# A state-space layer with a mixture of experts: groups turned at the head of a batch, GpSimd's first values tied to the second scan, the squares' maximum placed later, uneven loads of x, list values fetched for three singles

## The chip, the cores and the metric

The kernel runs on one core of a Trainium2 chip, in one launch. The metric is device time in microseconds (us). A core has five engines, each with its own instruction queue, that meet only through semaphores: TensorE (PE, its weight loads PEld), VectorE (DVE), ScalarE (ACT), GpSimd (POOL) and SyncE (SP), which here only issues DMAs. On-chip memory is SBUF, 128 partitions wide, and PSUM, eight banks of 512 float32 values in each partition, which TensorE writes.

## The reference

The input x has 16 sequences of 512 tokens of 128 values. After a layer norm, two branches are added to x:

```
xn   = layernorm(x)
Bm   = xn @ W_B + b_B ;  Cm = xn @ W_C + b_C
dt   = softplus((xn @ W_dt1 + b_dt1) @ W_dt2 + b_dt2)
phi  = cumsum(omega * dt, over the tokens)
real = cumsum(Bm * xn * cos(phi)) ;  imag = cumsum(Bm * xn * sin(phi))
y    = (Cm * (real * cos(phi) + imag * sin(phi))) @ W_out + b_out + D * xn

probs = softmax(xn @ Wg + bg), only the 2 largest of 8 kept, normalised
f    = sum over experts e of probs[e] * (gelu(xn @ W1[e] + b1[e]) @ W2[e] + b2[e])
out  = x + y + f
```

The experts have 512 hidden values; only the two chosen experts of a token count.

## The kernel before, in words

*Prologue.* SyncE loads x in four equal parts of 4 sequences (batches); VectorE's `moments(k)` forms the statistics of a part, GpSimd the inverse roots (`inverse_root`), VectorE and ScalarE the normalised rows (`norm`, `norm_part`), and TensorE turns them and forms the gate's logits. VectorE then finds the two experts of each token and its class (one of 28 pairs of experts); TensorE counts the classes (L426, L430), a scan (L821) and sums give each token its place `pos` in the order by class. In between, at L818, VectorE takes the maximum of the sums of squares of the weights, which ScalarE forms (`square`); GpSimd spreads it over the partitions (L328), and the scales of the float16 weights come from it. `row_gates` (L837) ends the rows.

*Scatter.* GpSimd writes the rows in their new order to `sorted_rows` in DRAM, 64 indirect DMAs (L338), one after another.

*Phase.* Meanwhile ScalarE (`softplus`, `whole_turns`) and VectorE (`total`, `to_turns`, `to_phase`) form the phase of the 16 batches. The two inputs of the sum lie in a ring of `EARLY` = 5 places.

*Recurrence.* For each batch b, ScalarE forms sine and cosine (`waves`), VectorE `recall(b)`: two products (L952, L953), a scan (L956), the result of the batch before (L976), the second scan (L960), two products, the next batch's content (L945, which reads PSUM) and a sum. TensorE forms per batch the products with W_B and W_C of the next batch (`write_part`, L468, `read_part`, L472) and `project` of the batch before (L458, L462), ScalarE copies the result (`keep_result`, L656), and GpSimd adds it to the output in DRAM by a DMA (`add_result`, L345). There are four places for results.

*Groups.* After the scatter, the sorted rows come back in 16 groups of 512 tokens (SyncE, L285, three places `xs`). A group is turned by TensorE (`turn_group`, L478), copied as float16 by ScalarE (`high`, L660), its remainder formed by VectorE (`keep_goes`, L986, L988, `low`, L982), and GpSimd forms the first value of the sum over experts, row times D (`start_mixed`, L351). `groups_at(b)` gives the groups that run with batch b: one with each of the batches 6 to 10, two with each of 11 to 15 and one with the last step. On every engine they come last in the batch (on GpSimd ahead of the result). The load of group g waits until g-3 has been turned, copied and multiplied.

*Items.* 91 items follow: 27 singles (one tile of 128 tokens and one expert, both read from a list that the kernel has computed, `single`) and 64 full ones (256 tokens). `layer1` and `layer2` run on TensorE, `gelu` and `hidden_high` on ScalarE, `hidden` and `mix` on VectorE. The values of a single are fetched into registers by `loaded` on each engine that needs them; TensorE fetches the next item's values halfway through `layer1`. When the units of a pair are complete, GpSimd adds them to their tokens' rows of the output by indirect DMAs (L370), 64 in all.

Each engine's program is written out in order; nothing reorders it afterwards.

Of the kernel before, what the change touches and what calls it, by code (L numbers as in the profile page):

```python
# [15 lines left out]
P = 128  # L16
# [8 lines left out]
SPL = B // LOADS  # L25
# [13 lines left out]
EARLY = 5  # L39
ACT_TILES = 2  # L40
# [25 lines left out]
def program(nc, x, W_B, b_B, W_C, b_C, W_dt1, b_dt1, W_dt2, b_dt2, omega, D_skip, W_out, b_out,  # L66
            W1, b1, W2, b2, Wg, bg, out):
    with ExitStack() as ctx:
# [56 lines left out]
        minus_half = sb("minus_half", [P, T // LOADS])  # L125
# [34 lines left out]
        single = sb("single", [P, N_SINGLE, 4], I32)  # L160
# [43 lines left out]
        before_res = flat(acc[:])[:, XR * QUAD * ROW:XR * QUAD * ROW + 2 * EARLY * SEQ].rearrange(  # L204
            "p (b v n) -> p b v n", v=2, n=SEQ)
        rel, soft = ([before_res[:, b % EARLY, v] for b in range(B)] for v in (0, 1))
# [51 lines left out]
        def _(sp):  # L258

            for i in range(LOADS):  # L260
                sp.dma_start(acc[:, i * SPL * TPB:(i + 1) * SPL * TPB, :].rearrange("p (b j) d -> p b j d", j=TPB),
                             x_seq[:, i * SPL:(i + 1) * SPL]).then_inc(x_in[i], 16)
            for i in range(LOADS):
                sp.wait_ge(x_in[i], 16)
                sp.dma_start(out_seq[:, i * SPL:(i + 1) * SPL],
                             acc[:, i * SPL * TPB:(i + 1) * SPL * TPB, :].rearrange("p (b j) d -> p b (j d)", j=TPB)
                             ).then_inc(x_out, 16)
# [24 lines left out]
        def _(pool):  # L292
# [21 lines left out]
            def inverse_root(k):  # L314
                ts = slice(k * T // LOADS, (k + 1) * T // LOADS)
                pool.wait_ge(var_done, k + 1)
                G.tensor_tensor(rstd[:, ts], vare[:, ts], minus_half[:], ALU.pow).then_inc(rstd_done, 1)
# [58 lines left out]
        def _(pe):  # L376
# [106 lines left out]
            for b in range(B + 1):  # L483
# [5 lines left out]
                for g in groups_at(b):  # L489
                    turn_group(g)  # L490
# [32 lines left out]
            pe.wait_ge(res_done, B)  # L523
# [14 lines left out]
            for n in range(N_ITEMS + 2):  # L538
                if n < N_ITEMS:
# [5 lines left out]
        def _(act):  # L545
# [70 lines left out]
            for i in range(PIECES):  # L616
                square(i)
# [455 lines left out]
```

## Time and profile before

| | us |
|---|---|
| median of 3 runs (lowest, highest) | 579.78 (579.43, 584.11) |
| the profiled execution's own time | 579.0 |
| its span, first to last instruction | 577.3 |

| engine | busy us | share of the span |
|---|---|---|
| TensorE (matmuls) | 415.8 | 72% |
| VectorE | 420.9 | 73% |
| ScalarE | 351.6 | 61% |
| GpSimd | 259.6 | 45% |

The mean granted clock of TensorE is 0.815 of full speed. The shares are means over stages that have different limits, so a change is read from the stage in which it lies. In the profile, "idle before" names what ended an engine's idle time; "issue" is time in which it waited for nothing that the profile shows. L12 is line 12 of the kernel.

### The profile page before, as it was taken

What the parts mean: (1) busy time and instruction counts of PE and PEld (TensorE: products, weight loads), DVE (VectorE), ACT (ScalarE), POOL (GpSimd) and SP (SyncE); (2) the same over time, 40 slices, a digit from 0 to 9 for tenths busy, and PEclk for the clock granted to TensorE, in tenths of its full rate; (3) what the DMA queues carried; (4) which work ended last, traced back from release to release, by engine and by line L of the source; (5) the groups of instructions that cost most, each with busy time, mean ns of one, the idle gap of its engine ahead of it and who ended that gap; (6) DMA issues with size and microseconds to landing.
All of it is one profiled execution on the core that took longest, in us unless ns stands there. A gap on an engine that the chain in (4) does not pass through costs nothing.

```text
span 577.3 us, 11775 instructions
## 1 busy us (share of the span) xinstructions
PE 415.8 (72%) x3392; PEld 298.7 (52%) x3392; DVE 420.9 (73%) x818; ACT 351.6 (61%) x695; POOL 259.6 (45%) x239
## 2 busy tenths in 40 slices
PE   0894211672298567776676888889999999999990
PEld 0451100120054233433345666668999999999980
DVE  5929499778899577787774544448888888888880
ACT  1779522995443211142213766669999999999970
POOL 5410028878788551223321000000567556568884
PEclk9998665557579856666656899999999999999995
DMA  8970001111111652233333000000323332223232
GB/s 275 398 227 2 1 15 39 44 44 45 44 35 34 122 111 44 38 77 58 60 65 46 1 1 2 3 2 2 31 22 29 30 28 26 26 26 30 26 28 21
DMA packets 30395, 31.11 MB, mean 54 GB/s; under 512 B 4016, under 2 KB 21120, under 8 KB 30336
## 3 DMA queue, kind: packets, MB, share of 16 engines
q0 software_dynamic: 13568, 12.89, 16.0%
q1 hardware_dynamic: 15008, 17.14, 9.4%
q8 instruction: 33, 0.54, 0.4%
q10 hardware_dynamic: 1760, 0.33, 0.3%
q14 instruction: 26, 0.21, 0.1%
HBM read 13.21 MB, written 17.07 MB: 52 GB/s over the span
## 4 chain that ended last, share of the span: by engine, by line
PE 45%; POOL 21%; issue 12%; DVE 12%; ACT 5%; DMA 3%; POOLq 1%; DVEq 0%; ACTq 0%; SPq 0%
POOL sorted_rows L338 15%; POOL out L370 7%; PE ps L499 6%; PE ps L516 5%; PE ps L501 5%; PE ps L515 5%; PE ps L500 5%; PE ps L517 4%; PE ps L462 4%; PE ps L458 3%; PE ps L472 3%; PE ps L478 2%; DMA acc<-in_L_attn_x 2%; DVE planes L713 2%; PE ps L389 2%
## 5 line engine op out<-in xcount | busy, mean ns | idle before, releaser
L682 ACT ACTIVATE exln<-ps,b1T,scl 128x256 f32<-128x256 f32 (+1 forms) x364 | 164.6, 534 | 32.1 <-DVE acc L1019 14.5
L370 POOL DMA_INDIRECT out<-shared,goes x64 | 115.6, 1807 | 143.1 <-DVE shared L1028 124.5
L515 PE MATMUL ps<-w2h,acc 128*128 x620 | 113.1, 219 | 1.2 <-DVE shared L1028 0.9
L517 PE MATMUL ps<-w2h,acc 128*128 x620 | 113.1, 219 | 0.0
L516 PE MATMUL ps<-w2l,acc 128*128 x620 | 113.0, 219 | 0.1
L1019 DVE SCALAR_TENSOR_TENSOR acc<-exln,scl,acc 128x1024 f16<-128x1024 f32 (+1 forms) x91 | 102.6, 1127 | 11.1 <-ACT acc L690 0.9
L338 POOL DMA_INDIRECT sorted_rows<-row,pos x64 | 92.2, 1441 | 33.5 <-issue 19.2
L499 PE MATMUL ps<-row,w 128*128 128x256 f16 (+1 forms) x364 | 95.4, 262 | 16.0 <-issue 15.9
L501 PE MATMUL ps<-row,w 128*128 128x256 f16 (+1 forms) x364 | 95.6, 263 | 0.0
L500 PE MATMUL ps<-row,w 128*128 128x256 f16 (+1 forms) x364 | 95.1, 261 | 0.0
L1016 DVE TENSOR_SCALAR acc<-exln,scl 128x512 f16<-128x512 f32 (+1 forms) x91 | 40.8, 448 | 54.7 <-ACT exln L682 54.7
L515 PEld LDWEIGHTS ps<-w2h,acc 128*128 128x128 f16 x620 | 60.6, 98 | 4.9 <-issue 1.7
L516 PEld LDWEIGHTS ps<-w2l,acc 128*128 128x128 f16 x620 | 60.6, 98 | 3.4 <-issue 0.2
L660 ACT CAST row<-ps 128x512 f16<-128x512 f32 x16 | 9.4, 586 | 85.7 <-PE ps L478 85.7
L690 ACT ACTIVATE acc<-exln,scl 128x512 f16<-128x512 f32 (+1 forms) x91 | 60.8, 668 | 0.0
L517 PEld LDWEIGHTS ps<-w2h,acc 128*128 128x128 f16 x620 | 60.6, 98 | 0.0
L472 PE MATMUL ps<-xnT,wC 128*128 128x512 f32 x32 | 26.7, 929 | 39.2 <-DVE exln L976 39.2
L416 PE MATMUL ps<-xnT,wdt 128*128 128x512 f32 x32 | 27.8, 977 | 32.9 <-ACT acc L603 22.2
L499 PEld LDWEIGHTS ps<-row,w 128*128 x364 | 35.6, 98 | 26.4 <-issue 21.4
L1028 DVE SCALAR_TENSOR_TENSOR shared<-ps,acc,shared 128x128 f32<-128x128 f32 (+1 forms) x155 | 47.9, 344 | 1.5 <-PE ps L517 1.3
L351 POOL TENSOR_TENSOR shared<-acc,skip 128x512 f32<-128x512 f32 x16 | 23.2, 1472 | 48.5 <-DMA acc<-sorted_rows 37.7
L462 PEld LDWEIGHTS ps<-wO,exln 128*128 128x128 f32 x128 | 31.1, 327 | 24.1 <-issue 17.3
(199 smaller groups left out, 708.0 us busy)
## 6 DMA issues: line engine op xcount, KB each, us to landing
acc<-sorted_rows SPq DMA_DIRECT2D x16, 274.0 KB, 3.1
acc<-in_L_attn_x SPq DMA_DIRECT2D x4, 1024.0 KB, 10.9
out<-acc SPq DMA_DIRECT2D x4, 1024.0 KB, 11.2
out<-acc POOLq DMA_DIRECT2D x16, 256.0 KB, 4.1
shared<-in_L_ffn_W SPq DMA_DIRECT2D x1, 2048.0 KB, 15.1
sorted_rows<-row,pos POOLq DMA_INDIRECT x64, 2.6
out<-shared,goes POOLq DMA_INDIRECT x64
b2diag<-b2out SPq DMA_DIRECT2D x16, 4.0 KB
```

The source lines that it names most:

```text
L338: G.indirect_dma_start(sorted_rows, bass.IndirectOffsetOnAxis(ap=pos[:, t:t + 1].bitcast(U32), axis=0), row[:, t, :], None, bounds_check=T ...
L370: G.indirect_dma_start(out, bass.IndirectOffsetOnAxis(ap=goes[:, u:u + 1].bitcast(U32), axis=0), mixed[:, u * D:(u + 1) * D], None, bounds ...
L462: mm = M.matmul(ps[:, 6 + b % 2, j * D:(j + 1) * D], ret[:, b % 2, j:SEQ:TPB], wO[:], start=False, stop=(j == TPB - 1), skip_group_check=True)
L499: M.matmul(o, hi, high, start=True, stop=False, skip_group_check=True)
L500: M.matmul(o, hi, low, start=False, stop=False, skip_group_check=True)
L501: mm = M.matmul(o, lo, high, start=False, stop=True, skip_group_check=True)
L515: M.matmul(o, a, his[c], start=(c == 0), stop=False, skip_group_check=True)
L516: M.matmul(o, a, los[c], start=False, stop=False, skip_group_check=True)
L517: mm = M.matmul(o, b, his[c], start=False, stop=(c == CH - 1), skip_group_check=True)
L682: S.activation(gel[n % 2][:, c, 0:width], flat_ps[:, (2 + 2 * (n % 2)) * 512 + c * width:][:, 0:width], ACT.Gelu, bias=biases[c][:, bass.d ...
L690: S.activation(hh[n % HR][:, 0:2, 0:width], gel[n % 2][:, 0:2, 0:width], ACT.Copy, scale=scl[:, 3:4]).then_inc(hh_act, 1)
L1019: V.scalar_tensor_tensor(out=b, in0=g, scalar=scl[:, 3:4], in1=a, op0=ALU.mult, op1=ALU.subtract).then_inc(hl_done, 1)
```

## The change

Six things change:

1. `groups_at` gives two groups to each of the batches 8 to 15, and none to another. On TensorE and ScalarE the groups' work comes ahead of the batch's own products and of `keep_result`; on VectorE it stays last.
2. `start_mixed` on GpSimd also waits for the second scan of its batch (`m2_done`).
3. The last `project` and the last two `keep_result` move behind the first single's work; the waits for them move with them, and the zero fills of the spare unit move to the first group.
4. The squares' maximum is taken after the positions are stored.
5. x is loaded in parts of 5, 5, 4 and 2 batches, with all that goes by parts.
6. The lists of the singles lie in three tiles, and values for three singles are fetched at once. The phase's ring has 6 places, and ScalarE's sixth `softplus` comes before the scales.

```diff
-SPL = B // LOADS
+PARTS = (0, 5, 10, 14, 16)
+GROUP = 3
+RING = 6
...
 def groups_at(b):
-    if b < 6:
-        return []
-    return [b - 6] if b < 11 else [g for g in (2 * b - 17, 2 * b - 16) if g < N_GROUPS]
+    return [2 * (b - B // 2), 2 * (b - B // 2) + 1] if B // 2 <= b < B else []
...
             for i in range(LOADS):
-                sp.dma_start(acc[:, i * SPL * TPB:(i + 1) * SPL * TPB, :].rearrange("p (b j) d -> p b j d", j=TPB),
-                             x_seq[:, i * SPL:(i + 1) * SPL]).then_inc(x_in[i], 16)
+                of = slice(PARTS[i], PARTS[i + 1])
+                sp.dma_start(acc[:].rearrange("p (b j) d -> p b j d", j=TPB)[:, of], x_seq[:, of]).then_inc(x_in[i], 16)
...
                 pool.wait_ge(ab_done, g + 1)
+                pool.wait_ge(m2_done, g // 2 + B // 2 + 1)
...
-            for b in range(B + 1):
+            for b in range(B):
+                for g in groups_at(b):
+                    turn_group(g)
                 if b + 1 < B:
                     write_part(b + 1)
                     read_part(b + 1)
                 if b > 0:
                     project(b - 1)
-                for g in groups_at(b):
-                    turn_group(g)
...
-            pe.wait_ge(res_done, B)
+            pe.wait_ge(content_done, B)
...
-                    w0, x0 = loaded(pe, single[0:1, n, 0:2], (E - 1) * FF, TOK)
-                    column.append((w0, xh[:, bass.ds(x0, P)], xl[:, bass.ds(x0, P)]))
+                    at = loaded(pe, single_at[0:1, n * 2:(n + GROUP) * 2], *[(E - 1) * FF, TOK] * GROUP)
+                    column.extend((w0, xh[:, bass.ds(x0, P)], xl[:, bass.ds(x0, P)])
+                                  for w0, x0 in zip(at[0::2], at[1::2]))
...
             for n in range(N_ITEMS + 2):
+                if n == 1:
+                    pe.wait_ge(ret_done, B)
                 if n < N_ITEMS:
                     layer1(n, *column[n], next_item if len(column) < n + 2 else int)
+                if n == 0:
+                    project(B - 1)
+                if n == 2:
+                    pe.wait_ge(res_done, B)
...
             for i in range(PIECES):
                 square(i)
+            softplus(EARLY)
...
-            for b in range(B + 2):
+            for b in range(B):
                 if b + 1 < B:
                     waves(b + 1)
+                if b == B - 1:
+                    S.preload_act_table(ACT.Gelu)
+                for g in groups_at(b):
+                    high(g)
                 if b >= 2:
                     keep_result(b - 2)
-                for g in groups_at(b):
-                    high(g)
...
-            dve.wait_ge(sumsq_done, PIECES)
-            V.tensor_reduce(topsq, sumsq.rearrange("p (w n) -> p w n", w=2), AX, ALU.max).then_inc(topsq_done, 1)
             dve.wait_ge(class_done, 1)
             dve.wait_ge(counted, 1)
...
             V.tensor_copy(pos[:], posf[:]).then_inc(pos_ready, 1)
+            dve.wait_ge(sumsq_done, PIECES)
+            V.tensor_reduce(topsq, sumsq.rearrange("p (w n) -> p w n", w=2), AX, ALU.max).then_inc(topsq_done, 1)
...
                 for g in groups_at(b):
+                    if g == 0:
+                        dve.wait_ge(dispatched, 16 * T)
+                        V.memset(gate_of[:, UNITS, :], 0.0)
...
                     keep_goes(g)
                     low(g)
```

TensorE's queue around the first groups, before (L478 turns a group, L468 and L472 are the products for the next batch, L458 and L462 the projection of the one before):

```order
L478 MATMUL ps<-ident,acc 128x128 [waits xs_in0]
L478 MATMUL ps<-ident,acc 128x128 x3
L468 MATMUL ps<-xnT,wB 128x512 [waits content_done]
L472 MATMUL ps<-xnT,wC 128x512 [waits ret_done]
L458 MATMUL ps<-b2diag,pT 128x512 [waits res_done]
L462 MATMUL ps<-wO,exln 128x128 [waits ret_done]
L462 MATMUL ps<-wO,exln 128x128 x3
L478 MATMUL ps<-ident,acc 128x128 [waits xs_in1]
```

and now (L481 turns, L471 and L475 are the products, L461 and L465 the projection):

```order
L481 MATMUL ps<-ident,acc 128x128 [waits xs_in0]
L481 MATMUL ps<-ident,acc 128x128 x3
L481 MATMUL ps<-ident,acc 128x128 [waits xs_in1]
L481 MATMUL ps<-ident,acc 128x128 x3
L471 MATMUL ps<-xnT,wB 128x512 [waits content_done]
L475 MATMUL ps<-xnT,wC 128x512 [waits ret_done]
L461 MATMUL ps<-b2diag,pT 128x512 [waits res_done]
L465 MATMUL ps<-wO,exln 128x128 [waits ret_done]
L465 MATMUL ps<-wO,exln 128x128 x3
L481 MATMUL ps<-ident,acc 128x128 [waits xs_in2,xl_done]
```

Two turns stand together at the head of a batch, in front of the products for the next one.

GpSimd's queue from the scatter on, before (L338 scatters, L345 adds a result to the output, L351 multiplies a group's rows by D; ISA is an instruction that configures the engine):

```order
L338 DMA sorted_rows<-row,pos 8192x137 x63
L345 DMA out<-acc 128x512 [waits res_done,consts_in,x_out]
L345 DMA out<-acc 128x512 [waits res_done] x3
L351 ISA
L351 TENSOR_TENSOR shared<-acc,skip 128x512 [waits ab_done,sin_done,xs_in0]
L345 DMA out<-acc 128x512 [waits res_done]
```

and now (L340, L347 and L354 are the same three):

```order
L340 DMA sorted_rows<-row,pos 8192x137 x63
L347 DMA out<-acc 128x512 [waits res_done,consts_in,x_out]
L347 DMA out<-acc 128x512 [waits res_done] x5
L354 ISA
L354 TENSOR_TENSOR shared<-acc,skip 128x512 [waits ab_done,m2_done,sin_done,xs_in0]
L354 TENSOR_TENSOR shared<-acc,skip 128x512 [waits ab_done,m2_done,sin_done,xs_in1]
```

Six results instead of four are added ahead of the first product, and that product has one wait more.

## Rows read from the trace of the kernel before

**Rows 1.** Busy time by stretch: PE, PEld, DVE, ACT, POOL, granted clock, DMA share, GB/s

```profile
256.00:304.00 48.00, 33.47 (x81) 18.02 (x80) 36.37 (x56) 11.74 (x21) 13.85 (x12) 0.61 0.36 69
316.00:400.00 84.00, 71.22 (x742) 55.50 (x741) 43.22 (x90) 61.18 (x155) 0.00 (x0) 0.96 0.01 2
```

**Rows 2.** Timeline of VectorE and TensorE in the prologue: start, length, idle before

```profile
6.37 3.19 DVE L713 BATCH_NORM_STATS2 planes<-acc 128x6 f32<-128x128 f32 x16 [6.37 <-DMA acc<-in_L_attn_x]
10.76 3.19 DVE L713 BATCH_NORM_STATS2 planes<-acc 128x6 f32<-128x128 f32 x16 [0.21 <-DMA acc<-in_L_attn_x]
...
16.07 1.94 PE L384 MATMUL ps<-ident,row 128*128 128x128 f32 x8 [16.07 <-ACT row L566]
28.97 1.13 PE L389 MATMUL ps<-xnT,spread 128*128 128x512 f32 x2 [0.79 <-ACT xnT L572]
```

**Rows 3.** Timeline of TensorE, VectorE and GpSimd around the weights' squares

```profile
56.47 1.65 PE L426 MATMUL ps<-exln,ones 128*128 128x512 bf16 x4 [3.69 <-DVE exln L799]
...
65.80 0.16 DVE L818 TENSOR_REDUCE sums<-sums 128x2 f32<-128x8 f32 x1 [8.65 <-ACT w L593]
76.87 0.19 DVE L832 CAST pos<-posf 128x64 int32<-128x64 f32 x1
...
81.10 1.31 POOL L338 DMA_INDIRECT sorted_rows<-row,pos  x1 [14.27 <-DVE row L837]
```

**Rows 4.** Timeline of ScalarE in the loop that forms the phase

```profile
129.91 0.71 ACT L630 ACTIVATE planes<-acc,cols 128x512 f32<-128x512 f32 x1
132.86 0.70 ACT L630 ACTIVATE acc<-acc,cols 128x512 f32<-128x512 f32 x1
139.12 0.72 ACT L630 ACTIVATE planes<-acc,cols 128x512 f32<-128x512 f32 x1 [1.45 <-DVE acc L925]
```

**Rows 5.** Timeline of VectorE and GpSimd in two batches ahead of the first group

```profile
179.68 0.68 DVE L952 TENSOR_TENSOR planes<-planes,exln 128x512 f32<-128x512 f32 x1
186.24 0.68 DVE L952 TENSOR_TENSOR planes<-planes,exln 128x512 f32<-128x512 f32 x1
...
186.23 3.20 POOL L338 DMA_INDIRECT sorted_rows<-row,pos  x1 [0.30 <-issue]
```

**Rows 6.** Timeline of GpSimd, ScalarE and VectorE where the last scatter ends

```profile
192.47 3.73 POOL L345 DMA_DIRECT2D out<-acc  x4
...
196.80 0.59 ACT L656 COPY acc<-ps 128x512 f32<-128x512 f32 x1 [9.75 <-DMA out<-acc]
...
197.83 0.24 DVE L986 TENSOR_SCALAR acc<-acc,scl 128x32 f32<-128x32 f32 x1 [4.96 <-DMA acc<-sorted_rows]
...
207.04 1.18 POOL L351 TENSOR_TENSOR shared<-acc,skip 128x512 f32<-128x512 f32 x1 [10.84 <-issue]
```

**Rows 7.** Timeline of VectorE and TensorE in batches with groups

```profile
238.19 3.27 DVE L960 TENSOR_TENSOR_SCAN planes<-pr,zeros 128x512 f32<-128x512 f32 x1
269.77 0.69 DVE L982 TENSOR_TENSOR row<-ps,row 128x512 f16<-128x512 f32 x1 [3.72 <-ACT row L660]
272.44 2.20 DVE L956 TENSOR_TENSOR_SCAN acc<-planes,zeros 128x512 f32<-128x512 f32 x1
283.09 0.69 DVE L982 TENSOR_TENSOR row<-ps,row 128x512 f16<-128x512 f32 x1 [3.73 <-ACT row L660]
...
262.02 2.08 PE L472 MATMUL ps<-xnT,wC 128*128 128x512 f32 x2 [3.84 <-DVE exln L976]
```

**Rows 8.** Timeline of TensorE at the first items, and of GpSimd's returns

```profile
316.03 0.28 PE L499 MATMUL ps<-row,w 128*128 x1
335.38 0.23 PE L501 MATMUL ps<-row,w 128*128 x1
336.10 0.23 PE L499 MATMUL ps<-row,w 128*128 x1 [0.49 <-issue]
...
402.84 1.68 POOL L370 DMA_INDIRECT out<-shared,goes  x1 [89.56 <-DVE shared L1028]
559.51 2.35 POOL L370 DMA_INDIRECT out<-shared,goes  x1 [0.30 <-issue]
```

More of the change, by code:

```diff
@@ L159, in program @@
         item = sb("item", [P, N_SINGLE], I32)
-        single = sb("single", [P, N_SINGLE, 4], I32)
+        single_at = sb("single_at", [P, N_SINGLE * 2], I32)
+        single_mix = sb("single_mix", [P, N_SINGLE * 2], I32)
+        single_e = sb("single_e", [P, N_SINGLE], I32)
         zeros = sb("zeros", [P, SEQ])
@@ L203, in program @@
         whole = [before_xs[:, 2 * SEQ:3 * SEQ], flat(gw)]
-        before_res = flat(acc[:])[:, XR * QUAD * ROW:XR * QUAD * ROW + 2 * EARLY * SEQ].rearrange(
+        before_res = flat(acc[:])[:, XR * QUAD * ROW:XR * QUAD * ROW + 2 * RING * SEQ].rearrange(
             "p (b v n) -> p b v n", v=2, n=SEQ)
-        rel, soft = ([before_res[:, b % EARLY, v] for b in range(B)] for v in (0, 1))
+        rel, soft = ([before_res[:, b % RING, v] for b in range(B)] for v in (0, 1))
         mixed = shared
@@ L630, in whole_turns @@
                 S.activation(whole[b % 2], turns[b % 2], ACT.Identity, bias=cols[:, 8:9]).then_inc(whole_done, 1)
-            for b in range(EARLY, B + EARLY):
+            for b in range(RING, B + RING):
                 if b < B:
                     softplus(b)
-                if b == EARLY + 1:
+                if b == RING + 1:
                     act.wait_ge(p_turned, 1)
                     S.copy(pT[:].rearrange("p g n -> p (g n)"), ps[:, 5, :]).then_inc(pT_done, 1)
-                whole_turns(b - EARLY)
+                whole_turns(b - RING)
             S.preload_act_table(ACT.Sin)
@@ L693, in _ @@
             act.wait_ge(items_ready, 1)
+            act.wait_ge(q1_done, B)
             for n in range(N_ITEMS):
+                if n == 1:
+                    act.wait_ge(out_done, B)
                 if n < N_SINGLE:
-                    e, = loaded(act, single[0:1, n, 3:4], E - 1)
+                    if n % GROUP == 0:
+                        each = loaded(act, single_e[0:1, n:n + GROUP], *[E - 1] * GROUP)
+                    e = each[n % GROUP]
                 elif (n - N_SINGLE) % 2 == 0:
@@ L711, in moments @@
                 dve.wait_ge(x_in[k], 16)
-                for t in range(k * T // LOADS, (k + 1) * T // LOADS):
+                ts = slice(PARTS[k] * TPB, PARTS[k + 1] * TPB)
+                for t in range(ts.start, ts.stop):
                     i = V.bn_stats(stats[:, t, :], acc[:, t, :])
@@ L742, in _ @@
             moments(1)
-            for b in range(0, SPL):
+            for b in range(0, PARTS[1]):
                 norm(b)
             moments(2)
-            for b in range(SPL, 2 * SPL):
+            for b in range(PARTS[1], PARTS[2]):
                 norm(b)
             moments(3)
-            for b in range(2 * SPL, B):
+            for b in range(PARTS[2], B):
                 norm(b)
@@ L1035, in _ @@
                 if 0 <= m < N_SINGLE:
-                    x0, q = loaded(dve, single[0:1, m, 1:3], TOK, UNITS * E)
+                    if m % GROUP == 0:
+                        each = loaded(dve, single_mix[0:1, 2 * m:2 * (m + GROUP)], *[TOK, UNITS * E] * GROUP)
+                    x0, q = each[2 * (m % GROUP):][:2]
                     units, gates_at = [mixed[:, bass.ds(x0, P)]], [every_gate[:, bass.ds(q, 1)]]
```

49 lines of the change are left out of this document (24 added, 25 removed).

## The prediction

> **What bounds the kernel now.** I read the slices of the page first, then the chain of waits, then the timelines of each engine at the places where the chain changes hands. No engine bounds the whole. Up to about 80 us VectorE's routing arithmetic sets the pace; from 81.10 to 192.47 GpSimd issues 64 scatters one after another; to 312 the last nine batches of the recurrence run together with the 16 groups of sorted rows; then come 91 items on TensorE, and GpSimd's returns behind them.
>
> In the third of these stages nobody is full. Between 256 and 304 VectorE is busy 36.4 of 48 us, ScalarE 11.7, and TensorE 33.5 at a granted clock of 0.61, most of it at the lower level of 1.2 GHz [rows 1]. Two batches just ahead of the first group are 6.56 us apart (186.24 - 179.68) [rows 5]; two batches with two groups each are 13.32 us apart (283.09 - 269.77), and VectorE stands 3.7 us in each, waiting for ScalarE's copy of the turned rows, while TensorE stands 3.84 us waiting for VectorE's result [rows 7]. That is a circle: TensorE turns a group last in its batch, VectorE can't end its batch without the group, and TensorE's next product needs VectorE.
>
> **The change, part by part.** The sum is made against the profiled execution, 577.3 us of span in a time of 579.0; that lies 0.8 under the median of the runs, 579.78.
>
> *Uneven loads of x.* The first load lands at 6.37 and VectorE's next batch of statistics waits for the second until 10.76 [rows 2]. A first load of 5 batches instead of 4 lands about a quarter of those 4.4 us later (1.1), its statistics take 5/4 of 3.19 (+0.8), and the second's, still ahead of the first normalised rows, another +0.8. TensorE's first turn moves from 16.07 to about 18.7; it gets 0.8 back where it stood idle at 28.97 [rows 2]. I take **+1.7**; bounds 0 and +3.
>
> *The squares' maximum later.* VectorE stands 8.65 us for it until 65.80 [rows 3]. Afterwards the scan needs only the counts, four matmuls that TensorE ends at 56.47 + 1.65 = 58.1 [rows 3]: about **-7.6**. The maximum then lies behind the positions (76.87 before, about 71 after), when the squares, done at 65.8 + 1.7, are there. The row-gates end near 74 and the scatter starts near 75 instead of 81.10. The loss of this cover would show if GpSimd's two all-reduces, formerly 14.27 us ahead of the scatter [rows 3], were not over in some 4 us: bounds -7.6 and 0.
>
> *Ring of six.* One of ScalarE's softplus steps moves in front of the scales, where ScalarE is idle. A round with it takes 2.95 us (132.86 - 129.91), one without 2.17 (1.45 + 0.72) [rows 4]: **-0.8**. The recurrence starts 6.7 us earlier.
>
> *The scatter.* Beside the recurrence it goes three to a batch of 6.56 us, one of them 3.20 us long [rows 5]. The recurrence begins 0.8 us earlier against the scatter, so about half a scatter more falls into its slow part. It ends at 192.47 - 5.9 + 0.2, about 186.8.
>
> *Batches 7 and 8.* Groups now begin at batch 8, so batch 7 runs without one. ScalarE's copy of result 4 still waits for a buffer that GpSimd frees only after the scatter: 4.3 us passed between 192.47 and 196.80 [rows 6], so it ends at about 191.7, and the waves of batch 8 at 193.6. VectorE is through batch 7 at 192.5: it waits 1.1 us, where before it stood 4.96 us for the load and more for the turned rows [rows 6]. Batch 8 takes 6.6, two group copies 1.7 and the memsets and a short wait 0.9: it ends at 202.8.
>
> *GpSimd's first op after its DMAs.* Its first product came 10.84 us after its last result DMA, and the wait is named issue, no engine [rows 6]. Before, it followed four DMAs; now six, the last of them needs result 5, near 194. So the product can't start before about 206.4, though its new wait (for batch 8's second scan) is over near 198. Load 3 needs it: it lands near 211, TensorE stands at its turn at the head of batch 9, and the products for batch 10 are queued behind. Batch 9 ends at 216.9 instead of 212. Both ends: 0 if the 10.84 us were mostly the waiting for rows (they came at 197.83, which leaves 9.2), and +6.
>
> *The rounds after it.* VectorE: 6.56 + 1.7 for two groups + what GpSimd's two products take from it. The trace has one scan of 2.20 with one product beside it and one of 3.27 with two, where about 1.2 is usual [rows 7]; so +1.0 for one, +2.1 for two. Between multiplications, one of which reads PSUM, I take 1.7, nearer to the row with two in succession; bounds 0.7 and 2.1. That is 10.0. TensorE at 1.2 GHz: per batch two turns 1.7, four products of about 2.0 = 9.6, from the pitch behind 262.02 [rows 7]; just hidden. The turns now have their predecessors' copies done a batch earlier; the odd group's load is issued when VectorE copies the group three back, near a batch's end, and lands 3 to 4 us later, 2 us into the next batch; TensorE's product for the batch after is needed 5.3 us into it, at +1.7 +0.9 +2.0 = 4.6. So the circle opens. Batch 10 takes 10.6, 11 to 14 take 10.0 each, 15 has one product less, 9.3: 216.9 + 10.6 + 40 + 9.3 = 276.8.
>
> The Trainium skill (SBUF — State Buffer, Who interferes with whom) speaks against the new place of GpSimd's products: a VectorE operation with two SBUF inputs and a GpSimd one that reads SBUF lock each other out for a whole instruction. By that rule multiplications are no better neighbours than scans and a batch costs the 2.1 of the row with two: 10.4 a batch, about 3 us more in all. The trace agrees for the scan, 3.27 against 1.2 [rows 7].
>
> *Items.* The first follows 1.1 us later and takes 1.4; then comes the last projection, 4.1 at the low clock. The second item begins at 276.8 + 6.6 = 283.4, before at 316.03 [rows 8]: **-32.6**, all the above included. Ahead of each single's second half TensorE waits for its list values: the matmuls at 335.38 and 336.10 are 0.72 apart, 0.49 of it idle [rows 8]; without a load I take 0.12, so 0.60 a load. 26 loads become 8: -10.8, and six values instead of two in each cost perhaps 0.1: **-10**. An item then takes 2.2 in place of 2.8; ScalarE, busy 61.2 of 84 us now [rows 1], has 2.04 of work an item and just keeps up.
>
> The tail moves along. Sum: 577.3 - 32.6 - 10 = 534.7 of span, a time of **536 us**.
>
> **The rivals.**
> *The forecast*, 536; its own range 528 to 546; chance 0.62.
> *Better, 522.* GpSimd's late start costs nothing (-5), its products take 0.7 a batch (-5), and the returns at the end lose the lag they have now: from 514 on they take 2.35 us each against 1.68 at their start [rows 8], which is worth about 4. For it: each is seen somewhere. Against: all three at once. 0.13.
> *The circle stays, 559.* If TensorE, at the head of a batch, waits so long for a load that VectorE lacks its product, the round stays at 13.3: seven rounds by 3.3. For it: DMA was near full when the first groups came. Against: the count above, 4.6 against 5.3. 0.08.
> *Values cost by number, 546.* If six values cost three times two, the 10 us are not won. For it: only loads of two are in the trace. 0.13. The Trainium skill (Runtime: NRT & Kernel Launch, Instruction fetch mechanics) puts a load of registers at some 200 ns each; by it the gain would be about 5 and the time 541.
> *The returns become the bound, 591: slower.* They start at 402.84 [rows 8], 42.6 earlier now, and there are 64. If VectorE keeps GpSimd as long as beside the recurrence, 3.20 + 0.30 [rows 5], they take 224 us: 360.3 + 224 + 5.3 + 1.7 = 591. It decides above 3.4 us a return. Against: none is over 2.35 + 0.30 now, and VectorE's items don't change. 0.02.
> *It does nothing, 580.* Only if VectorE lost elsewhere what it wins: 0.02.
>
> **The numbers.** 523 to 549 leaves out the upper two rivals, half of the better one's lower side, and what is wrong in several small terms. One per cent, 5.8 us, is what can be told from no change here. Faster 0.96, same 0.02, slower 0.02.
>
> **What would show it.** Right: a first scatter near 75; batch rounds of about 10 us between 217 and 277 with VectorE over 85% busy; the first product of GpSimd near 206 and VectorE idle about 5 us before 214; one load gap in three singles; second item near 283. Wrong: rounds of 13 us with VectorE waiting for the copy (circle); gaps of 1.5 us every third single (values); scatters starting after 80 (all-reduces); TensorE's idle time over 3 us a batch at head turns.

## The result and the profile after

The changed kernel took **539.82 us** (median of 4 runs, 538.71 to 540.28) against 579.61 of the kernel before in the same set: a ratio of 0.9295, 95% interval 0.9246 to 0.9344, so 7% faster. Forecast were 536, with a range of 523 to 549. A second set of 6 runs gave 539.51. The profiled execution took 538.71 us, with a span of 537.0.

The page of the changed kernel: busy time by engine, the granted clock in 40 slices, and two groups of GpSimd's instructions (busy us, mean ns | idle before).

```profile
PE 396.8 (74%) x3391; PEld 294.3 (55%) x3392; DVE 420.5 (78%) x819; ACT 352.6 (66%) x695; POOL 292.3 (54%) x239
PEclk9999755557569777887758989999999999999995
...
L373 POOL DMA_INDIRECT out<-shared,goes x64 | 138.6, 2165 | 109.3 <-DVE shared L1047 86.0 <-issue 23.3
L340 POOL DMA_INDIRECT sorted_rows<-row,pos x64 | 95.2, 1488 | 22.3 <-issue 19.2 <-DVE row L856 3.1
```

VectorE does the same 420 us of work in 40 us less. Where the time went is seen at five points of the timelines. First the prologue of the changed kernel (start, length, engine, line, idle before): TensorE's last logits, VectorE's scan over the counts, and the first scatter, 7.22 us ahead of its old place [rows 3].

```profile
39.81 1.96 PE L392 MATMUL ps<-xnT,spread 128*128 128x512 f32 x4
58.59 3.89 DVE L838 TENSOR_TENSOR_SCAN planes<-ps,exln 128x1792 f32<-128x1792 f32 x1 [1.08 <-PE ps L429]
73.88 1.31 POOL L340 DMA_INDIRECT sorted_rows<-row,pos  x1 [3.11 <-DVE row L856]
```

The scan waits for TensorE alone; the 8.65 us for the squares are gone. Then the changed kernel's passage from the scatter to the groups, on GpSimd, ScalarE, VectorE and TensorE:

```profile
188.28 3.71 POOL L347 DMA_DIRECT2D out<-acc  x4
...
192.53 0.59 ACT L667 COPY acc<-ps 128x512 f32<-128x512 f32 x1 [13.20 <-DMA out<-acc]
195.02 0.69 DVE L971 TENSOR_TENSOR planes<-planes,exln 128x512 f32<-128x512 f32 x1 [3.30 <-ACT exln L662]
200.46 1.12 PE L481 MATMUL ps<-ident,acc 128*128 128x128 f32 x4 [2.75 <-DMA acc<-sorted_rows]
203.32 0.75 DVE L964 SCALAR_TENSOR_TENSOR planes<-ps,cols,xnT 128x512 f32<-128x512 f32 x1 [2.91 <-PE ps L471]
206.11 2.76 POOL L354 TENSOR_TENSOR shared<-acc,skip 128x512 f32<-128x512 f32 x2 [8.97 <-issue]
210.27 0.63 PE L481 MATMUL ps<-ident,acc 128*128 128x128 f32 x4 [2.15 <-DMA acc<-sorted_rows]
```

Batch 8 starts at 195.02; in it TensorE's second turn stands before the products for batch 9 and waits for load 1, and VectorE waits 2.91 us for the product. The first product of GpSimd comes at 206.11, 8.97 us after the last DMA. Batch 8 ends at 206.46, batch 9 at 217.66, and then follow rounds of 9.66, 9.47 and 9.45. One round on VectorE (the batch begins at L971) with the pair of products on GpSimd beside it:

```profile
236.79 0.67 DVE L971 TENSOR_TENSOR planes<-planes,exln 128x512 f32<-128x512 f32 x1
240.90 0.65 DVE L981 TENSOR_TENSOR planes<-planes,exln 128x512 f32<-128x512 f32 x1
241.48 0.67 DVE L983 TENSOR_TENSOR planes<-planes,zbuf 128x512 f32<-128x512 f32 x1
242.74 1.01 DVE L988 TENSOR_TENSOR planes<-planes 128x512 f32<-128x512 f32 x1
243.68 1.15 DVE L1005 TENSOR_SCALAR acc<-acc,scl 128x32 f32<-128x32 f32 x1
...
245.42 0.23 DVE L1005 TENSOR_SCALAR acc<-acc,scl 128x32 f32<-128x32 f32 x1
245.64 0.68 DVE L1001 TENSOR_TENSOR row<-ps,row 128x512 f16<-128x512 f32 x1
246.24 0.68 DVE L971 TENSOR_TENSOR planes<-planes,exln 128x512 f32<-128x512 f32 x1
...
241.15 3.65 POOL L354 TENSOR_TENSOR shared<-acc,skip 128x512 f32<-128x512 f32 x2 [5.00 <-DVE planes L979]
```

No row of VectorE has an idle time: the waits of 3.7 us for the turned rows [rows 7] are gone. GpSimd's pair starts behind the second scan; the multiplications beside it (L981, L983) are not longer than without it, while the sum L988 takes 1.01 instead of 0.67 and the small scaling L1005 1.15 instead of 0.23. This is so in the steady rounds only: in batch 9 of the same trace L983 takes 1.66.

At the items TensorE starts the second one at 281.92 (before 316.03 [rows 8], so -34.1 where -32.6 was forecast), and waits for its list values once in three singles:

```profile
281.92 0.31 PE L502 MATMUL ps<-row,w 128*128 x1
300.01 0.23 PE L502 MATMUL ps<-row,w 128*128 x1 [1.43 <-issue]
307.64 0.23 PE L502 MATMUL ps<-row,w 128*128 x1 [0.77 <-issue]
...
362.36 1.68 POOL L373 DMA_INDIRECT out<-shared,goes  x1 [78.46 <-DVE shared L1047]
391.94 2.34 POOL L373 DMA_INDIRECT out<-shared,goes  x1 [0.31 <-issue]
```

From the second item to the first return 80.44 us pass instead of 86.81; from the first return to the end of the span 174.6 instead of 174.5. The tail moved along as forecast, although the returns now take 2.34 each from the twelfth on.

### The profile page after: what moved, and what is told of

Its sections match the earlier page's. It is cut to its first block, busy times and chain, and to the rows that moved or that the text cites. A ratio compares the mean times of both kernels' runs of the same rounds, so it can differ in the third digit from the quotient of the medians.

```text
span 537.0 us, 11739 instructions
## 1 busy us (share of the span) xinstructions
PE 396.8 (74%) x3391; PEld 294.3 (55%) x3392; DVE 420.5 (78%) x819; ACT 352.6 (66%) x695; POOL 292.3 (54%) x239
## 4 chain that ended last, share of the span: by engine, by line
POOL 35%; PE 24%; issue 17%; DVE 16%; DMA 5%; POOLq 1%; ACT 0%; DVEq 0%; ACTq 0%; SPq 0%
POOL out L373 18%; POOL sorted_rows L340 16%; PE ps L502 4%; PE ps L519 3%; PE ps L504 3%; PE ps L392 3%; PE ps L518 3%; PE ps L503 3%; DMA acc<-sorted_rows 3%; PE ps L520 2%; PE ps L387 2%; DVE row L1001 2%; DVE planes L732 1%; DVE acc L1005 1%; DVE planes L979 1%
## 5 line engine op out<-in xcount | busy, mean ns | idle before, releaser
L373 POOL DMA_INDIRECT out<-shared,goes x64 | 138.6, 2165 | 109.3 <-DVE shared L1047 86.0
L340 POOL DMA_INDIRECT sorted_rows<-row,pos x64 | 95.2, 1488 | 22.3 <-issue 19.2
L502 PE MATMUL ps<-row,w 128*128 128x256 f16 (+1 forms) x364 | 95.9, 264 | 13.7 <-issue 13.7
L354 POOL TENSOR_TENSOR shared<-acc,skip 128x512 f32<-128x512 f32 x16 | 27.2, 1716 | 42.9 <-DVE planes L979 33.9
L502 PEld LDWEIGHTS ps<-row,w 128*128 x364 | 36.3, 100 | 21.0 <-issue 16.1
L419 PE MATMUL ps<-xnT,wdt 128*128 128x512 f32 x32 | 26.0, 917 | 22.7 <-ACT acc L613 19.6
L465 PEld LDWEIGHTS ps<-wO,exln 128*128 128x128 f32 x128 | 31.1, 327 | 15.2 <-issue 14.4
L504 PEld LDWEIGHTS ps<-row,w 128*128 x364 | 36.4, 100 | 4.7
L503 PEld LDWEIGHTS ps<-row,w 128*128 x364 | 36.6, 101 | 2.9
## 6 DMA issues: line engine op xcount, KB each, us to landing
acc<-in_L_attn_x SPq DMA_DIRECT2D x1, 1024.0 KB, 13.7
out<-acc SPq DMA_DIRECT2D x1, 1024.0 KB, 11.2
```

The source lines that it names most:

```text
L340: G.indirect_dma_start(sorted_rows, bass.IndirectOffsetOnAxis(ap=pos[:, t:t + 1].bitcast(U32), axis=0), row[:, t, :], None, bounds_check=T ...
L373: G.indirect_dma_start(out, bass.IndirectOffsetOnAxis(ap=goes[:, u:u + 1].bitcast(U32), axis=0), mixed[:, u * D:(u + 1) * D], None, bounds ...
L502: M.matmul(o, hi, high, start=True, stop=False, skip_group_check=True)
L503: M.matmul(o, hi, low, start=False, stop=False, skip_group_check=True)
L504: mm = M.matmul(o, lo, high, start=False, stop=True, skip_group_check=True)
```

## Experiments

Every kernel is the changed one with the edit shown. The theory: **VectorE bounds the rounds, the turns' place opened the circle, the prologue and the scatter are one serial chain, and each fetch costs TensorE a wait.** The rivals stand in the expectations. The runs stand in three sets: the first four experiments, the next four, and the last three with the control. The kernel before had medians of 579.16, 580.45 and 583.28 in them. The changed kernel took 539.82 beside 579.61 (the result above) and 539.51 in the third set, and was not run in the second; the times are compared with 539.5 to 539.8. Its ratio to the kernel before is 0.9295 in the one and 0.9251 in the other, which is 2.6 us, so a smaller difference between two sets is not told by the time alone.

**The turns at the batch's tail again.**

```diff
-                for g in groups_at(b):
-                    turn_group(g)
                 if b + 1 < B:
                     write_part(b + 1)
                     read_part(b + 1)
                 if b > 0:
                     project(b - 1)
+                for g in groups_at(b):
+                    turn_group(g)
```

(and `high` behind `keep_result` on ScalarE)

> The changed kernel with the groups' turns (TensorE) and their copies (ScalarE) put back behind the batch's own products and results; all else stays, batches 8 to 15 still have two groups each. Theory of the circle: the place in the batch closes or opens it, so the rounds go back from 9.46 to about 13.3 us, seven of them, and the time rises by 27 us, to about 567. Rival: the two-per-batch schedule from batch 8 with GpSimd's later products is enough, the place in the batch is worth little; rounds of about 9.5 to 10.5, time 540 to 547.

Measured 553.4 us, ratio 0.9553 (0.9517 to 0.9588): +13.7, between the two. VectorE's waits are back, smaller; the windows of the two kernels from 227 to 265 have the same columns as [rows 1]. The kernel with the turns at the tail:

```profile
227.00:265.00 38.00, 29.17 (x77) 16.98 (x77) 30.15 (x48) 10.23 (x18) 13.35 (x11) 0.63 0.36 69
...
229.97 0.69 DVE L1001 TENSOR_TENSOR row<-ps,row 128x512 f16<-128x512 f32 x1 [1.78 <-ACT row L671]
242.30 0.69 DVE L1001 TENSOR_TENSOR row<-ps,row 128x512 f16<-128x512 f32 x1 [2.65 <-ACT row L671]
```

The changed kernel:

```profile
227.00:265.00 38.00, 30.48 (x93) 17.93 (x93) 38.00 (x61) 13.44 (x22) 17.86 (x12) 0.78 0.39 86
```

VectorE is busy 30.15 of 38 us with the turns last and all of it with the turns first. The rounds there are 11.75 (five in 58.75 us) against 9.46. So of the 3.9 us by which a round with two groups fell, 2.3 come from the place. The other 1.6 lie between this kernel and the one before, and no run divides them; the products' new wait is 0.4 of a round by the next run. The circle was real, but 13.3 was not its price alone.

**GpSimd's products without the wait for the second scan** (the line `pool.wait_ge(m2_done, g // 2 + B // 2 + 1)` taken out).

> The changed kernel without the wait of GpSimd's first products for the second scan of their batch; they then start as soon as their rows are there and fall beside scans. Theory: a scan is the worse neighbour (before: 3.27 us with two products beside it against 1.2), so each pair costs the batch about 1 us more than now, 7 batches, +6 us: 546. Rival by the rule of the Trainium skill (SBUF — State Buffer, Who interferes with whom), by which any operation with two SBUF inputs loses the same: no change, 540. Second rival: products that start earlier let loads 3 and on come earlier, -1 to -3 us: 538.

Measured 541.08 us, ratio 0.9328 (0.9292 to 0.9364): +1.3 to +1.6, too little to be told by the time alone; the rounds tell it. The products start when their rows land, one beside the scan, one beside the multiplications:

```profile
234.41 1.50 DVE L978 TENSOR_TENSOR_SCAN planes<-pr,zeros 128x512 f32<-128x512 f32 x1
235.83 2.18 DVE L980 TENSOR_TENSOR acc<-acc,exln 128x512 f32<-128x512 f32 x1
...
233.26 1.57 POOL L353 TENSOR_TENSOR shared<-acc,skip 128x512 f32<-128x512 f32 x1 [5.20 <-DMA acc<-sorted_rows]
235.97 1.48 POOL L353 TENSOR_TENSOR shared<-acc,skip 128x512 f32<-128x512 f32 x1
```

The scan loses 0.3, the multiplication 1.5 (others of its kind take 0.66); rounds are 9.84 (four in 39.35 us), +0.38. A scan is not the worse neighbour here: it lost less than the multiplication. The wait is worth 0.4 a round, not 1.

**The squares' maximum ahead of the scan again.**

```diff
+            dve.wait_ge(sumsq_done, PIECES)
+            V.tensor_reduce(topsq, sumsq.rearrange("p (w n) -> p w n", w=2), AX, ALU.max).then_inc(topsq_done, 1)
             dve.wait_ge(class_done, 1)
...
             V.tensor_copy(pos[:], posf[:]).then_inc(pos_ready, 1)
-            dve.wait_ge(sumsq_done, PIECES)
-            V.tensor_reduce(topsq, sumsq.rearrange("p (w n) -> p w n", w=2), AX, ALU.max).then_inc(topsq_done, 1)
```

> The changed kernel with the maximum of the squares taken before the scan again. Theory: everything from the scan to the scatter's end is one chain, so the 7.3 us by which the scan came earlier come back whole: +7.3, time 547. Rival: part of it is absorbed where VectorE waits for the scatter's last results (batch 8) or where the first product is late: +3 to +5, 543 to 545.

Measured 547.0 us, ratio 0.9447 (0.9409 to 0.9484): +7.2 to +7.5, the serial theory. The old wait is back to the hundredth:

```profile
67.07 0.16 DVE L837 TENSOR_REDUCE sums<-sums 128x2 f32<-128x8 f32 x1 [8.65 <-ACT w L603]
```

**One single's values at a time** (`GROUP = 1`).

> The changed kernel with the values of one single fetched at a time (27 fetches instead of 9) from the three new lists. Theory from the two traces: the stretch from the second item to the first return was 86.8 us before and is 80.4 now, so +6.4, time 546, with gaps of about 0.5 us a single. The prediction's pricing (0.60 a fetch, six values as dear as two): +10, 550. Rival: the three separate lists or another change carries part of the gain, +3 to +4.

Measured 545.01 us, ratio 0.9399 (0.9363 to 0.9434): +5.2 to +5.5, between the 6.4 of the two traces and the 3 to 4 of the rival, and half of the prediction's 10. Its waits for a fetch of two values are those of before:

```profile
302.17 0.23 PE L502 MATMUL ps<-row,w 128*128 x1 [0.53 <-issue]
305.09 0.23 PE L502 MATMUL ps<-row,w 128*128 x1 [0.49 <-issue]
```

All of TensorE's idle time from the second item to the first return is 12.25 us here (12.44 before) and 8.36 in the changed kernel. The stretch is 85.28 us here, 80.44 there. So 18 fetches more cost 4.8, 0.27 each. The other 1.5 of the 6.4 between the kernels is not the number of fetches: it all lies in the first items, where the stretch from the second item to the same later fetch is 11.50 us before, at a granted clock of 0.71, and 9.97 here, at 0.84; behind it 59.79 and 59.83 us pass. The Trainium skill (Runtime: NRT & Kernel Launch, Instruction fetch mechanics) states about 200 ns a register, of loads that the runtime inserts. Here four values more in a fetch cost 0.61 us on average (1.10 against 0.49), 0.15 each.

**A ring of five.**

```diff
-RING = 6
+RING = 5
...
-            softplus(EARLY)
```

> The changed kernel with the phase's ring at 5 places again and no sixth softplus step ahead of the scales. Theory from the scatters' rows: with the ring of six the recurrence begins 0.45 us earlier against the scatter, one scatter more (23 instead of 22) falls beside it, and that one costs 3.20 + 0.30; the scatter lasted 114.4 us, before 111.4. So with five places the recurrence starts 0.8 later, but 42 scatters are done by then and the scatter ends about 2.6 to 3 us earlier, near 185.4; the time falls by 2 to 3 us, to 537. Rival, the prediction's: 0.8 is lost and nothing comes back, 540.5. A second rival: the scatter ends earlier, but ScalarE's waves hold batch 8 anyway, 540.

Measured 536.44 us, ratio 0.9247 (0.9211 to 0.9282). The trace refutes the reason given: the recurrence starts 66.69 us after the first scatter instead of 65.92, as priced, and meets 22 scatters instead of 23, as counted, but seven of them are long and the scatter lasts 115.1. So the count beside the recurrence does not set this length; both traces of the changed kernel have 114.4, and the control, below, gives all the lengths. The first item comes at 276.67 (276.42 and 278.18 in two traces of the changed kernel). The ratio's interval is that of the control (0.9251, 0.9218 to 0.9284), the median is 3 us lower, and this set had no run of the changed kernel: whether five places are better stays open; that six bring anything to the time is not shown.

**Equal loads of x** (`PARTS = (0, 4, 8, 12, 16)`).

> The changed kernel with x in four equal parts again. Prediction: the uneven parts cost +1.7, so -1.7 here, 538. Reading of the two traces: TensorE's last logits came 0.36 us later with uneven parts, so -0.4, 539.4. Rival: the uneven parts are worth something that the head hides (the last part's statistics are shorter), +0.5 to +1, 540.5.

Measured 538.76 us, ratio 0.9285 (0.9254 to 0.9317): -0.8 to -1.1, not told apart from nothing by the time alone. The traces tell more. With equal parts, in three kernels, the first scatter starts at 73.15, 73.24 and 73.25; with uneven parts, in nine that have the late maximum, between 73.66 and 74.71, mean 74.27. The uneven parts cost 1.1 us. The 0.36 read from one pair of traces was the luck of two executions.

**Four results instead of six ahead of the first products.**

```diff
-                if b >= 2:
-                    add_result(b - 2)
+                for r in {6: (), 7: (), 8: (4, 5, 6)}.get(b, (b - 2,) if b >= 2 else ()):
+                    add_result(r)
```

> The changed kernel with four results instead of six added to the output ahead of GpSimd's first two products; results 4, 5 and 6 are added behind them. Theory: the first product is late (206.11, 8.97 us after the engine's last DMA, ended by issue) because a set-up of the engine begins only after the last DMA; then it comes about 9 to 11 us after the fourth result's DMA near 192, at 201 to 203, load 3 lands 3 to 4 us earlier, TensorE's wait of 2.15 at the head of batch 9 goes and batches 9 and 10 end 1 to 2 us earlier: 538 to 539. Rival: the late product is the waiting for the second scan of batch 8 and for DMA work, whatever stands ahead: first product at 206, no change, 540.

Measured 538.28 us, ratio 0.9271 (0.9241 to 0.93): -1.2 to -1.5, in the range that was expected, but not told by the time alone. GpSimd in this kernel:

```profile
190.16 3.72 POOL L347 DMA_DIRECT2D out<-acc  x4
204.63 2.32 POOL L354 TENSOR_TENSOR shared<-acc,skip 128x512 f32<-128x512 f32 x2 [10.76 <-ACT rbuf L660]
```

The product stands 10.76 us behind the last DMA (8.97 and 9.35 in the two traces of the changed kernel, 10.84 before [rows 6]). Here the scatter ended 1.9 later and the product still came 1.5 sooner, so what stands ahead of it counts. But the distance isn't fixed: it is 10.0 to 11.0 in the four traces with four DMAs ahead and 7.8 to 9.4 in the ten with six. Batches 8 and 9 took 19.9 us together, where the two traces of the changed kernel have 22.6 and 23.9.

**The gates' scaling and the token numbers on ScalarE.**

```diff
                 S.copy(xh[:, g * QUAD * P:(g + 1) * QUAD * P], ps[:, g % 2, :]).then_inc(xh_done, 1)
+                S.activation(gate_of[:, g * QUAD:(g + 1) * QUAD, :], xs[g % XR][:, :, D + 1:], ACT.Copy,
+                             scale=scl[:, 4:5])
+                S.copy(goes[:, g * QUAD:(g + 1) * QUAD], xs[g % XR][:, :, D].bitcast(I32)).then_inc(goes_done, 1)
...
-                    keep_goes(g)
                     low(g)
...
             dve.wait_ge(init_done, N_GROUPS)
+            dve.wait_ge(goes_done, N_GROUPS)
```

> The changed kernel with the scaling of the gates and the copy of the token numbers of each group (0.23 + 0.16 us on VectorE, two groups a batch) on ScalarE instead. Theory: VectorE bounds the rounds of 9.46 us, so a round falls by 0.8 to 8.7 and, where GpSimd's products no longer fall beside the 1.15 us gate scaling, by up to 1.5; seven rounds, -5 to -8 us: 533 to 535. Rival: TensorE at the lower level needs 9.6 a batch and becomes the bound, or two more steps on ScalarE delay the rows: -1 to 0, 539 to 540.

Measured 534.07 us (529.22 to 535.89), ratio 0.9186 (0.9146 to 0.9226): -5.4 to -5.8, within the theory's range, but the round fell only to 9.08. VectorE of this kernel:

```profile
240.87 1.66 DVE L986 TENSOR_TENSOR planes<-planes,zbuf 128x512 f32<-128x512 f32 x1
243.12 1.02 DVE L991 TENSOR_TENSOR planes<-planes 128x512 f32<-128x512 f32 x1
245.26 0.68 DVE L974 TENSOR_TENSOR planes<-planes,exln 128x512 f32<-128x512 f32 x1
254.34 0.68 DVE L974 TENSOR_TENSOR planes<-planes,exln 128x512 f32<-128x512 f32 x1
```

Two reasons. The two small steps had lengths of 0.23 and 0.16, but the group's next instruction, behind both, started 0.22 after the first (245.42 and 245.64 in the round above): neighbours overlap, and what a step costs is its pitch, 0.44 a batch for two groups, not 0.8. And the loss to GpSimd's pair found another victim: L986 takes 1.66 instead of 0.67. 9.46 - 0.44 + 0.07 = 9.09. Seven rounds explain 2.7 us of the gain; the rest isn't placed. The trace was taken from the slowest of the six runs, 535.89, so part of the rest lies in runs without one.

**The first values formed for 2 of each 128 columns.**

```diff
-                G.tensor_tensor(mixed[:, g * QUAD * P:(g + 1) * QUAD * P].rearrange("p (u d) -> p u d", u=QUAD),
-                                xs[g % XR][:, :, 0:D], skip[:, None, :].to_broadcast([P, QUAD, D]), ALU.mult
+                G.tensor_tensor(mixed[:, g * QUAD * P:(g + 1) * QUAD * P].rearrange("p (u d) -> p u d", u=QUAD)[:, :, 0:2],
+                                xs[g % XR][:, :, 0:2], skip[:, None, 0:2].to_broadcast([P, QUAD, 2]), ALU.mult
```

> The changed kernel with GpSimd's first values formed for 2 of each 128 columns only (the others of the product of row and D are left out). All waits and the loads' order stay; what goes is the time in which GpSimd reads and writes SBUF beside VectorE. Theory: VectorE is busy without a gap in the rounds, and the products cost it 1.2 us of 9.46 (L988 1.01 instead of 0.67, L1005 1.15 instead of 0.23), so rounds fall to 8.2 to 8.3 and the time by 8 to 9 us, to 531. Rival: TensorE, at the lower level with 9.6 us of work, or the loads become the bound as soon as VectorE is quicker: rounds 9 or more, -3 or less, 537.

Measured 528.46 us, ratio 0.9055 (0.9022 to 0.9088): -11.1, more than the 8 to 9 expected. (The kernel leaves out the other 126 columns, so its output isn't that of the reference.) The steps that were lengthened in the rounds are short again, L988 and L1005 among them, and rounds take 8.19 or some 8.75; in the longer ones TensorE's product is late:

```profile
238.74 0.75 DVE L964 SCALAR_TENSOR_TENSOR planes<-ps,cols,xnT 128x512 f32<-128x512 f32 x1 [0.49 <-PE ps L471]
239.40 0.68 DVE L988 TENSOR_TENSOR planes<-planes 128x512 f32<-128x512 f32 x1
240.00 0.23 DVE L1005 TENSOR_SCALAR acc<-acc,scl 128x32 f32<-128x32 f32 x1
```

So VectorE bounds the round of 9.46, GpSimd's products take 1.26 of it, and behind them lies a wait of 0.5 us for TensorE, whose turns wait up to 2.6 us for their rows. The rounds from batch 10 on give 5.4 us; batches 8 and 9 took 19.0 instead of 22.6 and 23.9, and 9.15 instead of 11.26 pass from the start of batch 15 to the first item.

**Three edits together** (ScalarE's two steps, four results first, equal loads).

> The changed kernel with three edits tried singly: the gates' scaling and the token numbers on ScalarE, four results instead of six ahead of GpSimd's first products, and x in four equal parts. If they add: 539.8 - 5.7 - 1.5 - 1 = 531.5. Rival: the earlier products and the quicker rounds meet at load 3, which then holds TensorE at the head of batch 9, and only the larger gain stays: 534.

Measured **529.56 us** (527.84 to 532.43), ratio 0.9086 (0.9048 to 0.9125), beside 539.51 of the control: -9.95, where the three alone add up to 7.4 to 8.4; the forecast was 531.5. It is faster than both kernels. The first product stands at 201.42, batch 8 ends at 202.97 instead of 206.46, rounds take 9.08, the first item comes at 267.63.

**The same, and in batch 8 the products for batch 9 ahead of the turns.**

```diff
+                if b == B // 2:
+                    write_part(b + 1)
+                    read_part(b + 1)
                 for g in groups_at(b):
                     turn_group(g)
```

> As the kernel with three edits, and in batch 8 alone TensorE forms the products for batch 9 ahead of the two turns. In batch 8 VectorE waited 2.9 us for TensorE's product, behind a turn that waited for load 1. Theory: those 2.9 go, but the next turn needs load 3, which needs GpSimd's first product, so 1 us at most is left: 530.5 against 531.5. Rival: the whole 2.9 is won, 528.6. Second rival: nothing, as load 3 sets the end of batch 9 anyway.

Measured 528.96 us, ratio 0.9077 (0.9038 to 0.9116): not told apart from 529.56. Batch 8 ended at 202.36, 0.6 sooner, and batch 9, at whose head the turn waited 2.60 us for load 3, at 213.46, 0.7 later. The wait of 2.9 was already down to 0.46 by the earlier start.

**The control: the changed kernel again.**

> The changed kernel itself once more, as the control for the three kernels beside it and for the runs before: 539.8 us. Its scatter lasted 114.4 us with 6 scatters over 3 us; in five of the seven kernels derived from it 115 to 116.2 with 7. If that length is an accident of the execution and not of the kernel, it may come out either way here, and the first item then lies within 1 us of 276.4 all the same.

Measured 539.51 us, ratio 0.9251 (0.9218 to 0.9284). Its scatter lasted 114.4 again, but the first item came at 278.18, not within 1 us of 276.4 as expected, and its batch 8 took much longer:

```profile
195.75 0.69 DVE L971 TENSOR_TENSOR planes<-planes,exln 128x512 f32<-128x512 f32 x1 [3.34 <-ACT exln L662]
210.20 0.67 DVE L971 TENSOR_TENSOR planes<-planes,exln 128x512 f32<-128x512 f32 x1
219.66 0.67 DVE L971 TENSOR_TENSOR planes<-planes,exln 128x512 f32<-128x512 f32 x1
```

14.45 and then 9.46, where the other trace of the same kernel had 11.44 and 11.20. The two batches together, 23.9 and 22.6, are the thing to price; which of them has the stall changes from one execution to the next. The scatter's length takes two values in the thirteen traces of the changed kernel and its variants, 114.2 to 114.4 with six scatters over 3 us (six traces) and 115.1 to 116.2 with seven (seven traces); neither the ring nor another edit explains which: three edits have seven each alone and six together. Both traces of the changed kernel itself have six, so it is not shown either that one kernel takes both values.

**What no run takes back.** Put back one by one, the parts cost 13.7 (the turns' place), 7.3 (the maximum), 5.3 (the fetches) and 1.4 us (the products' wait), while no gain is shown of the ring, and the uneven loads cost about 1: less than 27 of the 39.8 us. No run puts `groups_at` back, nor the last projection to its old place, nor the one tile of lists. By the traces the stretch from the start of batch 6 to that of batch 15 fell by 25.0 us (111.6 to 86.6), and 13.8 of these came back with the turns at the tail; the other 11.2 are most likely what two batches without groups and the pairs from batch 8 on are worth, but that is argued and not shown. From the start of batch 15 to the second item 16.8 us pass instead of 18.2.

## Why the prediction was right, point by point

The time was 3.8 us above the forecast and the mechanism that carried most of it held. Several terms were wrong in size and cancelled.

| term | forecast | measured |
|---|---|---|
| uneven loads | +1.7 | +1.1 (three kernels against nine) |
| squares' maximum | -7.6 | -7.2 to -7.5 |
| ring of six | -0.8 for the recurrence | -0.8, none of it on the path |
| scatter's length | +0.2 | +3.0 (1 trace of before) |
| start of batch 8 | 193.6 | 195.02 |
| end of batch 8 | 202.8 | 206.46 |
| first product of GpSimd | 206.4 | 206.11 (two errors that cancel) |
| end of batch 9 | 216.9 | 217.66 |
| a round | 10.0 | 9.46 |
| second item | 283.4 | 281.92 |
| list values | -10 | about -5 (fetches), -6.4 (stretch) |
| tail | 0 | +0.1 |

*The squares' maximum.* Right in mechanism and size. The two all-reduces, whose cover was in doubt, ended before the row-gates, which still release the first scatter.

*Scatter.* The step that failed: "It ends at 192.47 - 5.9 + 0.2". The scatter lasted 3.0 longer. The recurrence met 23 scatters instead of 22, where half a scatter was taken at the price of an average one; but with the ring of five it met 22 and seven were long all the same, so the count is not the cause. As the same kernel with its variants shows either six or seven long ones, and the kernel before was traced once (five), how much of the 3.0 belongs to the change stays open.

*Batch 8.* "Two group copies 1.7 and the memsets and a short wait 0.9" missed that TensorE's second turn stands ahead of the product for batch 9, and load 1 landed only at 200.46. The late load of a group at the head of a queue was foreseen for batch 9 and not for batch 8.

*Batch 9.* The first product came where it was put, and fewer DMAs ahead of it brought it sooner: that they delay it holds. The 0.3 us between forecast and trace are luck: the last DMA ended at 197.14, 1.6 later than 206.4 - 10.84, and the product followed it by 8.97 instead of 10.84. The price at batch 9, 14.1 us, was too high; 11.2 in one trace, 9.46 in the other. VectorE did not stand for 5 us there, as TensorE's wait was 2.15 us. Batches 8 and 9 together were forecast as 23.3 and took 22.6 and 23.9.

*The rounds.* The circle opened as counted. The term that was too large is the loss to GpSimd, 1.7 where 1.26 was measured; with it and 1.64 for two groups (four steps' pitches of 0.22 and 0.60, 1.7 in the forecast) 6.56 + 1.64 + 1.26 = 9.46. The Trainium skill (SBUF — State Buffer, Who interferes with whom) was set against the 1.7 with 2.1 a batch; the trace agrees that the two engines take time from each other (with thin products the 1.26 vanish), not with that size.

*List values.* The step that failed is "six values instead of two in each cost perhaps 0.1". They cost TensorE 0.77 and 1.43 in turn, 1.10 on average, against 0.49 for two: more than twice for three times as many. That lies between the 0.59 of the forecast and the 1.47 of the rival that values cost by number: of the 10 us half was there. The stretch from the second item to the first return fell 3.6 us short of what was counted on, and the second item came 1.5 early: 534.7 + 3.6 - 1.5 = 536.8, the span of 537.0; the median lies another 1.1 over the profiled execution.

*The returns.* They start 40.5 us earlier and take 2.34 each instead of 1.54 to 1.68 from 391.94 on, earlier than before, where this began near 514. It cost nothing: TensorE is busy 100.00 of the 100 us between 400 and 500 in both kernels, and a pair of returns follows a pair of full items every 5.3. Neither the gain of 4 of the better rival nor the bound of the slower one came. But that bound is nearer than the prediction's "It decides above 3.4 us a return": 3.4 is about where the kernel would be as slow as before. By the prediction's own numbers 534.7 - 5.3 - 360.3 = 169.1 us hold 64 returns of 2.64 from start to start, and the trace has 2.65 from 391.94 on, with no wait for VectorE between them. The tail did not lengthen by it: with one single's values at a time the returns took 116.3 us in all instead of 138.5, and from the first return to the end of the span it was 174.6 as well.

## What to carry to other kernels

When two engines wait for each other once in a round, look for the instruction that stands last in the one's queue and is needed for the other's next step; moving it to the head, with its input ready a round earlier, took 2.3 us from each round. Price a step by the distance from its start to the next start, not by its length, and don't price a fetch of six values like one of two (1.10 against 0.49 us here). A term under 1 us, and where between two neighbouring stages a stall lies, can't be read from one trace of each kernel: compare the stages' sum, or several kernels with the same part.

## What the runs showed of the hardware

GpSimd's first elementwise product comes 8 to 11 us after the last DMA that it issued (8.97 and 9.35 in two traces of the changed kernel, 10.84 before, 7.83 to 11.00 in all kernels), and 13.8 to 14.7 us after the last scatter with four DMAs between, 16.7 to 17.9 with six; what it waits for stays open. The profile names issue there, or a step of ScalarE whose count was reached long before. An order of work that puts few DMAs ahead of it brings it sooner. Its products of 128x512 lengthen VectorE's work by 1.3 us a pair in the rounds of the changed kernel (1.7 at its first pair, 1.8 without the wait for the scan), and which instruction pays differs: a scaling of 128x32 (0.23 to 1.15) in one kernel, a product of 128x512 (0.67 to 1.66) in another, a scan and a product (0.3 and 1.5) in a third. TensorE's granted clock between 227 and 265 was 0.63 with waits of some 3 us a round ahead of its products and rounds of 11.75, 0.78 and 0.82 in the two traces of the changed kernel with rounds of 9.46, and 0.90 with thin products; but with the same rounds of 9.08 it was 0.87 in the kernel with ScalarE's two steps and 0.72 in the one with three edits. So the length of the rounds alone does not set how much of the time TensorE spends at its upper level of 2.4 GHz, and VectorE stayed busy 37.9 of 38 us even at 0.72.
